# Wide attention of a fused two-layer network: mixing and output one unit later, mixing ahead of the output

## The chip, the cores and the metric

One core of one Trainium2 chip. The metric is the device time of one execution in microseconds (us), the median over several runs.

## What is computed

Two transformer layers on 2048 tokens of width 256 (32 sequences of 64), each with a cross-attention and a feed-forward part behind a layer norm. The third of the four parts is the one that matters here, the wide attention:

```python
q = rmsnorm((hidden @ Wq).reshape(B, 64, 16, 128), gq)     # 256 -> 16 heads of 128
k = rmsnorm((encoder @ Wk).reshape(B, 64, 16, 128), gk)    # 128 -> 16 heads of 128
v = (encoder @ Wv).reshape(B, 64, 16, 128)
attn = softmax(einsum('bqhd,bkhd->bhqk', q, k) / sqrt(128))
out = einsum('bhqk,bkhd->bqhd', attn, v).reshape(B, 64, 2048) @ Wo
x = x + out
```

The kernel folds `Wv` and `Wo` of each head into one 128x256 matrix beforehand. So the probabilities are mixed with the raw context rows (this gives y, 128 wide for each head), and y is multiplied by the folded matrix.

## The kernel before, in words

The four parts run one after another, each as a software pipeline written out by hand for every engine. The helper `pipeline` (L37) takes a list of (lag, stage): in step s it calls each stage, in the order of the list, for the unit s - lag. That order is the order of the instructions in the engine's queue. Two bodies of steps are unrolled, the rest is a loop, and behind it come as many steps as the largest lag, in which only the late stages have a unit left. Between the engines there are only semaphores, counted by units.

In `attention_wide` (L1530) a unit is a tile of 128 tokens (two sequences) and four of the 16 heads: 16 tiles, 64 units, eight to a body. Each unit passes these stages:

- `project` (L1706), TensorE: keys (3 matmuls of 512 columns, L1713) and queries (6, L1720), each product in high and low parts of fp32r. ScalarE squares them (L1797), VectorE sums (L1850), GpSimd takes the root (L1949), VectorE scales keys and queries (L1866).
- `turn_keys` (L1746), `turn_queries` (L1739): four transposes each, copied out by ScalarE (L1813, L1808).
- `scores` (L1702): 8 small fp32 matmuls. VectorE takes the maximum and subtracts it (the shift, L1843), ScalarE the exponential (L1791), VectorE the sum (L1855) and its inverse (L1858), GpSimd scales (L1942).
- `turn_probs` (L1731): two transposes, copied by ScalarE (`copy_probs`, L1803) to the buffer `pt`.
- `mix` (L1758): four fp32 matmuls, contraction over 64 rows, of `pt` with the context rows, to the PSUM buffer `y_ps`. ScalarE copies the high part to `y` (`y_high`, L1818), VectorE makes the low part (`y_low`, L1874).
- `output` (L1769): 12 matmuls of 256 columns, which sum over the four units of a tile in `o_ps`. After the fourth VectorE adds the residual (L1926) and SyncE stores the tile.

Once in four units (one tile) TensorE also turns the normalised x (`turn_x`, L1780), which ScalarE and VectorE split into a high (L1826) and a low part (L1917); `turn_probs` of the same step waits for the latter, as both use the PSUM buffer `t_ps`. VectorE adds the two experts' rows and normalises x once a tile as well.

The stages of the mixing have these lags: `turn_probs` 11, `output` 12, `mix` 11, in TensorE's list in this order. `y` lies in a stretch of the expert weights' buffer (so the profile's rows call it e_weights), which is free in this part. `y_ps` and `pt` are single.

SyncE's queue counts tiles: for tile t it loads x, stores the middle x of tile t-1, stores the result of tile t-3 once its residual is added, and loads the residual and the context rows of tile t-1.

Of the kernel before, what the change touches and what calls it, by code (L numbers as in the profile page):

```python
# [16 lines left out]
P = 128  # L17
TOKENS = 2048
DIM = 256
DK = DIM // P  # L20
CDIM = 128
SEQ = 64
# [39 lines left out]
def wait(eng, sem, count):  # L62

    if not isinstance(count, int) or count > 0:
        eng.wait_ge(sem, count)
# [22 lines left out]
def f32(ap):  # L88
    return ap.bitcast(F32)
# [1440 lines left out]
def attention_wide(nc, x_mid, x_out, ctx_v, ctxt_v, w, gq_v, gk_v, ident, minus_half, spare):  # L1530
# [6 lines left out]
    QUAD = 4  # L1537
# [4 lines left out]
    PAIRS = QUAD // 2  # L1542
# [3 lines left out]
    with ExitStack() as stack:  # L1546
        x_in, ys, slot, share = (KEPT[n] for n in ("x", "rows", "slot", "share"))

        def sb(name, shape, dt=F32):
            if name in KEPT["places"]:  # L1550
                return KEPT["places"][name]
            return stack.enter_context(nc.sbuf_tensor("w_" + name, shape, dt))
# [3 lines left out]
        def sem(name):  # L1556
            return layer_semaphore(nc, stack, held, "w_" + name)

        def bank(name, shape):
            return stack.enter_context(nc.psum_tensor("w_" + name, shape, F32))  # L1560
# [9 lines left out]
        rows = sb("rows", [P, 2, 2, DIM])  # L1570
# [27 lines left out]
        psums = sb("psums", [P, QUAD])  # L1598
        rsums = sb("rsums", [P, QUAD])
        pn = sb("pn", [P, 2, QUAD, SEQ])  # L1600
        pt = sb("pt", [P, PAIRS, P])
        y = spare[:, 0:2 * QUAD * P].rearrange("p (a h n) -> p a h n", a=2, h=QUAD)

        def y_by_bank(part):

            return y[:, part].rearrange("p (a c) n -> p c a n", c=2)

        q_ps = bank("q_ps", [P, QW])
        k_ps = bank("k_ps", [P, QW])
# [2 lines left out]
        t_ps = bank("t_ps", [P, 512])  # L1612
        y_ps = bank("y_ps", [P, 2, 2 * PAIRS, P])
        o_ps = bank("o_ps", [P, 512])
# [22 lines left out]
        pt_made, pt_out, y_made, y_hi, y_lo, o_made, res_made = (sem(n) for n in (  # L1637
            "pt_made", "pt_out", "y_made", "y_hi", "y_lo", "o_made", "res_made"))

        def tile_of(u):  # L1640

            return u.j * 2 + u.m // NQ, u.m // NQ, u.m % NQ
# [3 lines left out]
        def count(u, i):  # L1646

            return u.n * 2 + i + 1

        with nc.Block() as block:  # L1650
# [43 lines left out]
            def _(pe):  # L1694
# [54 lines left out]
                def mix(u):  # L1749
                    t, s, q = tile_of(u)  # L1750
                    if q == 0:
                        pe.wait_ge(cdup_in[s], 32 * (u.j + 1))
                    pe.wait_ge(pt_out, u.n + 1)
                    wait(pe, y_lo, u.n)
                    for b in range(2):
                        for par in range(2):
                            rows = slice(par * SEQ, (par + 1) * SEQ)
                            mm = pe.matmul(y_ps[:, par, 0:PAIRS, b * SEQ:(b + 1) * SEQ], cdup[rows, s, b, :],  # L1758
                                           pt[rows, :, b * SEQ:(b + 1) * SEQ], start=True, stop=True)
                    mm.then_inc(y_made, 1)  # L1760

                def output(u):
                    t, s, q = tile_of(u)
                    pe.wait_ge(y_lo, u.n + 1)
                    if q == 0:
                        wait(pe, res_made, t)
                    for h in range(QUAD):
                        for a, b in ((0, 0), (1, 0), (0, 1)):
                            mm = pe.matmul(o_ps[:, 0:DIM], y[:, a, h, :], w.product(b, q * QUAD + h),  # L1769
                                           start=(q + h + a + b == 0), stop=(q == NQ - 1 and h == QUAD - 1 and b == 1))  # L1770
                    mm.then_inc(o_made, 1)

                def turn_x(u):
# [5 lines left out]
                    for k in range(DK):  # L1779
                        mm = pe.transpose(t_ps[:, k * P:(k + 1) * P], xn[:, k * P:(k + 1) * P], ident[:])  # L1780
                    mm.then_inc(xnt_made, 1)

                pipeline(pe, UNITS, PER, [(8, project), (7, turn_x), (9, turn_keys), (10, scores), (11, turn_probs),
                                          (9, turn_queries), (12, output), (11, mix)], 2)

            @block.scalar
            def _(act):
                def exps(u):
                    act.wait_ge(shift_made, u.n + 1)
                    wait(act, pn_made, u.n)  # L1790
                    act.activation(probs[:], shifted[:], ACT.Exp).then_inc(exp_made, 1)  # L1791

                def square(u):
                    for i, (ready, ps) in enumerate(((k_made, k_ps), (q_made, q_ps))):
                        act.wait_ge(ready, u.n + 1)
                        wait(act, ssq_made, count(u, i) - 2)
                        act.activation(squares[:, i, :, 0:HD], ps[:].rearrange("p (h d) -> p h d", h=QUAD), ACT.Square,  # L1797
                                       scale=float(HD) ** -0.5).then_inc(sq_made, 1)

                def copy_probs(u):  # L1800
                    act.wait_ge(pt_made, u.n + 1)
                    wait(act, y_made, u.n)
                    act.copy(pt[:].rearrange("p a n -> p (a n)"), t_ps[:, 0:PAIRS * P]).then_inc(pt_out, 1)  # L1803

                def copy_queries(u):
                    act.wait_ge(t_made, count(u, QUERY))
                    wait(act, s_made, u.n - 1)
                    act.activation(qt[:, u.m % 2], turn_ps[:], ACT.Copy, scale=gains[:, 2:3]).then_inc(qt_out, 1)  # L1808

                def copy_keys(u):  # L1810
                    act.wait_ge(t_made, count(u, KEY))
                    wait(act, s_made, u.n - 1)
                    act.copy(kt[:, u.m % 2], turn_ps[:]).then_inc(kt_out, 1)  # L1813

                def y_high(u):
                    act.wait_ge(y_made, u.n + 1)
                    wait(act, o_made, u.n)
                    act.copy(y_by_bank(0), y_ps[:, :, 0:PAIRS, :]).then_inc(y_hi, 1)  # L1818

                def x_high(u):  # L1820
                    t, s, q = tile_of(u)
                    if q != 0:
                        return
                    act.wait_ge(xnt_made, t + 1)
                    wait(act, q_made, t * NQ)
                    act.copy(xnt[:, 0], t_ps[:, 0:DIM].rearrange("p (k n) -> p k n", k=DK)).then_inc(xnt_hi, 1)  # L1826

                act.wait_ge(gain_made, 1)
                act.wait_ge(made, 1)
                pipeline(act, UNITS, PER, [(8, square), (7, x_high), (9, copy_keys), (11, copy_probs),  # L1830
                                           (9, copy_queries), (11, y_high), (10, exps)], 2)

            @block.vector
            def _(dve):
# [36 lines left out]

                def y_low(u):
                    dve.wait_ge(y_hi, u.n + 1)
                    dve.tensor_tensor(y_by_bank(1), y_ps[:, :, 0:PAIRS, :], f32(y_by_bank(0)), ALU.subtract).then_inc(y_lo, 1)  # L1874

                def add_expert(i):
                    def add(u):
# [42 lines left out]
                def add_residual(u):  # L1920
                    t, s, q = tile_of(u)
                    if q != NQ - 1:
# [9 lines left out]
                pipeline(dve, UNITS, PER, [(8, sum_squares(KEY)), (7, x_low), (8, sum_squares(QUERY)),  # L1932
                                           (3, add_expert(0)), (4, add_expert(1)), (5, layer_norm), (6, layer_norm_apply),
                                           (8, normalise(KEY)), (10, maxima), (8, normalise(QUERY)), (10, shift),
                                           (11, y_low), (10, sum_probs), (12, add_residual)], 2)

            @block.gpsimd
            def _(pool):
# [431 lines left out]
```

## Time and profile before

| what | us |
|---|---|
| median of 3 runs | 899.67 |
| lowest, highest | 897.57, 904.63 |
| the profiled execution, its own time | 897.77 |
| its span from first to last instruction | 896.1 |
| wide attention, first mixing to last output | 388.7 to 793.0 |

The profile is one execution. On a row of the timeline the first number is the start, the second the duration; a matmul's duration includes its passage through the array, so the time that a group takes of TensorE is read from its start to the start of the next group. The wait in square brackets is idle time before the instruction, with what ended it.

### The profile page before, as it was taken

How to read it: one execution, taken by the hardware profiler on the slowest of the kernel's cores; microseconds unless marked ns; L12 is line 12 of the kernel's file. 1: busy time of each engine (PE TensorE's matmuls, PEld its weight loads, DVE VectorE, ACT ScalarE, POOL GpSimd, SP SyncE). 2: the span in 40 equal slices, each digit the busy share in tenths (PEclk: the TensorE clock that was granted, in tenths of full speed). 3: DMA queues.
4: the chain of work that ended last, by engine and by line, in shares of the span. 5: the costliest groups of instructions: out<-in, count | busy, mean ns of one | idle time of the engine just before them, and what ended most of it. 6: DMA issues, size and time to landing. Idle time of an engine off the chain costs nothing. (4 is left out here: it accounts for less than half of the span.)

```text
span 896.1 us, 21920 instructions
## 1 busy us (share of the span) xinstructions
PE 755.3 (84%) x6612; PEld 639.5 (71%) x6612; DVE 634.8 (71%) x1487; ACT 523.0 (58%) x1188; POOL 494.4 (55%) x746
## 2 busy tenths in 40 slices
PE   0588787538699995599999999999999999769997
PEld 0567676437487884378888888888888888657886
DVE  5489998447557673477887878888878887537884
ACT  3578887337379673255555556555555565426664
POOL 6268886640177793455555555555655553216664
PEclk9999998755599998699999999999999999989999
DMA  3722111078023332201011111110111110001221
GB/s 97 182 80 64 56 38 38 25 253 316 25 83 94 106 98 71 74 28 46 28 36 38 38 44 38 44 44 27 34 38 38 44 31 19 8 30 60 76 71 53
DMA packets 59296, 58.50 MB, mean 65 GB/s; under 512 B 14458, under 2 KB 55806, under 8 KB 58466
## 3 DMA queue, kind: packets, MB, share of 16 engines
q1 hardware_dynamic: 55826, 48.42, 17.1%
q0 software_dynamic: 3408, 9.31, 3.6%
q8 instruction: 32, 0.52, 0.2%
q14 instruction: 30, 0.25, 0.1%
HBM read 42.11 MB, written 15.60 MB: 64 GB/s over the span
## 5 line engine op out<-in xcount | busy, mean ns | idle before, releaser
L1949 POOL TENSOR_TENSOR w_rnorm<-w_ssq,minus_half 128x4 f32<-128x4 f32 x128 | 129.2, 1020 | 17.2 <-DVE w_ssq L1850 15.4
L1942 POOL TENSOR_TENSOR w_pn<-w_probs,w_rsums 128x256 f32<-128x256 f32 x64 | 39.2, 613 | 169.5 <-DVE w_rsums L1858 169.5
L1769 PE MATMUL w_o_ps<-w_weights,e_weights 128*128 128x256 f32 x768 | 108.1, 291 | 1.4 <-DVE e_weights L1874 1.4
L1720 PE MATMUL w_q_ps<-w_weights,w_xnt 128*128 128x512 f32 x384 | 103.4, 405 | 0.1
L1850 DVE TENSOR_REDUCE w_ssq<-w_squares 128x4 f32<-128x516 f32 x128 | 87.6, 688 | 18.8 <-ACT w_squares L1797 16.5
L1769 PEld LDWEIGHTS w_o_ps<-w_weights,e_weights 128*128 128x128 f32 x768 | 96.6, 192 | 1.6 <-DVE e_weights L1874 1.6
L1818 ACT CAST e_weights<-w_y_ps 128x512 fp32r<-128x512 f32 x64 | 37.7, 589 | 90.0 <-PE w_y_ps L1758 89.9
L1720 PEld LDWEIGHTS w_q_ps<-w_weights,w_xnt 128*128 128x128 f32 x384 | 72.4, 192 | 21.2 <-DVE w_qn L1866 4.1
L1874 DVE TENSOR_TENSOR e_weights<-w_y_ps,e_weights 128x512 fp32r<-128x512 f32 x64 | 44.1, 690 | 37.9 <-ACT e_weights L1818 37.4
L1713 PE MATMUL w_k_ps<-w_weights,w_cts 128*128 128x512 f32 x192 | 62.3, 433 | 4.8 <-DVE w_kn L1866 3.9
L1797 ACT ACTIVATE w_squares<-w_q_ps 128x512 f32<-128x512 f32 x64 | 38.3, 598 | 45.6 <-PE w_q_ps L1720 45.6
L1451 POOL DMA_INDIRECT e_xb<-normed_scratch,e_source x39 | 38.4, 985 | 47.4 <-DVE e_source L1335 35.2
L1866 DVE TENSOR_TENSOR w_kn<-w_k_ps,w_rnorm 128x512 f32<-128x512 f32 x64 | 44.2, 690 | 26.0 <-POOL w_rnorm L1949 25.0
L1020 PE MATMUL e_wide_ps<-e_weights,e_xbt 128*128 x234 | 49.2, 346 | 3.5 <-issue 1.7
L1808 ACT ACTIVATE w_qt<-w_turn_ps,w_gains 128x512 f32<-128x512 f32 x64 | 44.1, 689 | 6.5 <-PE w_turn_ps L1739 1.6
L650 POOL TENSOR_TENSOR n_pn<-n_probs,n_rsums 128x768 f32<-128x768 f32 (+1 forms) x32 | 32.8, 1047 | 27.2 <-DVE n_rsums L611 27.2
L1758 PE MATMUL w_y_ps<-w_pt,w_cdup 64*128 64x128 f32 x512 | 46.2, 299 | 0.1
L1020 PEld LDWEIGHTS e_wide_ps<-e_weights,e_xbt 128*128 128x128 f32 x234 | 37.6, 191 | 11.3 <-issue 10.7
L1866 DVE TENSOR_TENSOR w_qn<-w_q_ps,w_rnorm 128x512 f32<-128x512 f32 x64 | 44.1, 690 | 0.7 <-POOL w_rnorm L1949 0.6
L1702 PE MATMUL w_s_ps<-w_kt,w_qt 128*64 128x64 f32 x1024 | 43.9, 228 | 0.0
L1713 PEld LDWEIGHTS w_k_ps<-w_weights,w_cts 128*128 128x128 f32 x192 | 31.4, 190 | 16.5 <-DVE w_kn L1866 4.6
L1702 PEld LDWEIGHTS w_s_ps<-w_kt,w_qt 128*64 128x64 f32 x1024 | 35.0, 137 | 10.6 <-issue 10.5
(265 smaller groups left out, 2027.7 us busy)
## 6 DMA issues: line engine op xcount, KB each, us to landing
rows_scratch<-e_yb SPq DMA_DIRECT2D x39, 128.0 KB
n_xt<-in_x_dram SPq DMA_DIRECT2D x16, 128.0 KB, 2.4
n_xres<-in_x_dram SPq DMA_DIRECT2D x16, 128.0 KB, 2.1
x_scratch<-n_xres SPq DMA_DIRECT2D x16, 128.0 KB, 1.7
w_weights_raw<-in_w_wo_dram SPq DMA_DIRECT2D x1, 2048.0 KB, 13.6
w_weights_raw<-in_w_wq_dram SPq DMA_DIRECT2D x1, 2048.0 KB, 13.5
normed_scratch<-ternary SPq DMA_DIRECT2D x4, 512.0 KB, 13.1
w_xt<-x_scratch SPq DMA_DIRECT2D x16, 128.0 KB, 2.1
```

Source lines behind the costliest of these rows:

```text
L1020: mm = pe.matmul(wide_ps[s % 2][:, 0:GU], xbt[:, s % 2, a, k, :], w1[:, b, bass.ds(expert_of[s], 1), k * GU:(k + 1) * GU].rearrange("p e n ...
L1702: mm = pe.matmul(s_ps[half, h, :], qt[:, u.m % 2, h, half], kt[:, u.m % 2, h, half], start=True, stop=True)
L1713: mm = pe.matmul(k_ps[:], cts[:, s, a, :], wk[:, b, cols], start=(a + b == 0), stop=(b == 1))
L1720: mm = pe.matmul(q_ps[:], xnt[:, a, k, :], wq[:, b, k, cols], start=(a + b + k == 0), stop=(b == 1 and k == DK - 1))
L1758: mm = pe.matmul(y_ps[:, par, 0:PAIRS, b * SEQ:(b + 1) * SEQ], cdup[rows, s, b, :], pt[rows, :, b * SEQ:(b + 1) * SEQ], start=True, stop=True)
L1769: mm = pe.matmul(o_ps[:, 0:DIM], y[:, a, h, :], w.product(b, q * QUAD + h), start=(q + h + a + b == 0), stop=(q == NQ - 1 and h == QUAD - ...
L1808: act.activation(qt[:, u.m % 2], turn_ps[:], ACT.Copy, scale=gains[:, 2:3]).then_inc(qt_out, 1)
L1850: dve.tensor_reduce(ssq[:, i, :], squares[:, i], X, ALU.add).then_inc(ssq_made, 1)
L1866: dve.tensor_tensor(out[:, u.m % 2, :].rearrange("p (h d) -> p h d", h=QUAD), ps[:].rearrange("p (h d) -> p h d", h=QUAD), rnorm[:, i, :, ...
L1874: dve.tensor_tensor(y_by_bank(1), y_ps[:, :, 0:PAIRS, :], f32(y_by_bank(0)), ALU.subtract).then_inc(y_lo, 1)
L1942: pool.tensor_tensor(pn[:, u.m % 2], probs[:], rsums[:, :, None].to_broadcast([P, QUAD, SEQ]), ALU.mult).then_inc(pn_made, 1)
L1949: pool.tensor_tensor(rnorm[:, i, :], ssq[:, i, :], minus_half[:].to_broadcast([P, QUAD]), ALU.pow).then_inc(rnorm_made, 1)
```

## The change

`pt` and `y` get two buffers each, used by the parity of the unit. The copies into them wait for the reader two units back instead of one. `mix` goes from lag 11 to 12 and `output` from 12 to 13, with `y_high`, `y_low` and the addition of the residual one step later too; in TensorE's list `mix` now stands ahead of `output`.

```diff
-        pt = sb("pt", [P, PAIRS, P])
-        y = spare[:, 0:2 * QUAD * P].rearrange("p (a h n) -> p a h n", a=2, h=QUAD)
+        pt = sb("pt", [P, 2, PAIRS, P])
+        y = spare[:, 0:4 * QUAD * P].rearrange("p (s a h n) -> p s a h n", s=2, a=2, h=QUAD)
...
                 pipeline(pe, UNITS, PER, [(8, project), (7, turn_x), (9, turn_keys), (10, scores), (11, turn_probs),
-                                          (9, turn_queries), (12, output), (11, mix)], 2)
+                                          (9, turn_queries), (12, mix), (13, output)], 2)
...
                 def copy_probs(u):
                     act.wait_ge(pt_made, u.n + 1)
-                    wait(act, y_made, u.n)
-                    act.copy(pt[:].rearrange("p a n -> p (a n)"), t_ps[:, 0:PAIRS * P]).then_inc(pt_out, 1)
+                    wait(act, y_made, u.n - 1)
+                    act.copy(pt[:, u.m % 2].rearrange("p a n -> p (a n)"), t_ps[:, 0:PAIRS * P]).then_inc(pt_out, 1)
...
                 def y_high(u):
                     act.wait_ge(y_made, u.n + 1)
-                    wait(act, o_made, u.n)
-                    act.copy(y_by_bank(0), y_ps[:, :, 0:PAIRS, :]).then_inc(y_hi, 1)
+                    wait(act, o_made, u.n - 1)
+                    act.copy(y_by_bank(u.m % 2, 0), y_ps[:, :, 0:PAIRS, :]).then_inc(y_hi, 1)
...
                 pipeline(act, UNITS, PER, [(8, square), (7, x_high), (9, copy_keys), (11, copy_probs),
-                                           (9, copy_queries), (11, y_high), (10, exps)], 2)
+                                           (9, copy_queries), (12, y_high), (10, exps)], 2)
...
                                            (8, normalise(KEY)), (10, maxima), (8, normalise(QUERY)), (10, shift),
-                                           (11, y_low), (10, sum_probs), (12, add_residual)], 2)
+                                           (12, y_low), (10, sum_probs), (13, add_residual)], 2)
```

The operands of `mix`, `output` and `y_low` take the buffer `u.m % 2` in the same way.

## Rows read from the trace of the kernel before

**Rows 1.** The page, busy us (share of the span), instructions.

```profile
PE 755.3 (84%) x6612; PEld 639.5 (71%) x6612; DVE 634.8 (71%) x1487; ACT 523.0 (58%) x1188; POOL 494.4 (55%) x746
```

**Rows 2.** Windows: steady part and a late stretch; columns in the first line.

```profile
core 0: us, PE busy (x) PEld busy (x) DVE busy (x) ACT busy (x) POOL busy (x), PEclk, DMA share, GB/s
389.90:765.99 376.09, 373.36 (x3274) 312.77 (x3274) 300.27 (x631) 218.81 (x427) 207.00 (x286) 1.00 0.12 35
...
786.00:790.00 4.00, 3.91 (x22) 3.49 (x22) 0.00 (x0) 0.41 (x2) 0.00 (x0) 0.57 0.01 2
```

**Rows 3.** Waits, 400 to 740 us: who for whom, us in total, times, longest.

```profile
ACT e_weights L1818 <- PE w_y_ps L1758: 73.8, 53, 1.4
...
DVE e_weights L1874 <- ACT e_weights L1818: 19.2, 28, 0.8
...
PEld w_q_ps L1720 <- DVE w_qn L1866: 3.1, 12, 0.3
...
PE w_t_ps L1731 <- DVE w_xnt L1917: 1.6, 7, 0.2
```

**Rows 4.** Timeline of TensorE, one ordinary unit: start us, us, what.

```profile
600.54 0.96 PE L1713 MATMUL w_k_ps<-w_weights,w_cts 128*128 128x512 f32 x3
601.34 1.56 PE L1720 MATMUL w_q_ps<-w_weights,w_xnt 128*128 128x512 f32 x6
602.74 0.60 PE L1746 MATMUL w_turn_ps<-ident,w_kn 128*128 128x128 f32 x4
603.27 0.69 PE L1702 MATMUL w_s_ps<-w_kt,w_qt 128*64 128x64 f32 x16
...
604.16 0.63 PE L1739 MATMUL w_turn_ps<-ident,w_qn 128*128 128x128 f32 x4
604.55 1.67 PE L1769 MATMUL w_o_ps<-w_weights,e_weights 128*128 128x256 f32 x12
606.14 0.72 PE L1758 MATMUL w_y_ps<-w_pt,w_cdup 64*128 64x128 f32 x8
606.79 0.96 PE L1713 MATMUL w_k_ps<-w_weights,w_cts 128*128 128x512 f32 x3
```

**Rows 5.** Timeline of ScalarE beside it: copy of the queries, high copy.

```profile
604.83 0.69 ACT L1808 ACTIVATE w_qt<-w_turn_ps,w_gains 128x512 f32<-128x512 f32 x1
606.91 0.59 ACT L1818 CAST e_weights<-w_y_ps 128x512 fp32r<-128x512 f32 x1 [1.39 <-PE w_y_ps L1758]
```

**Rows 6.** Timeline of TensorE, a unit that also turns x.

```profile
587.44 0.96 PE L1713 MATMUL w_k_ps<-w_weights,w_cts 128*128 128x512 f32 x3
588.28 1.66 PE L1720 MATMUL w_q_ps<-w_weights,w_xnt 128*128 128x512 f32 x6
589.77 0.38 PE L1780 MATMUL w_t_ps<-ident,w_xn 128*128 128x128 f32 x2
```

**Rows 7.** Timeline, the unit of the first output and the next.

```profile
395.17 0.69 DVE L1866 TENSOR_TENSOR w_qn<-w_q_ps,w_rnorm 128x512 f32<-128x512 f32 x1
...
396.40 0.96 PE L1713 MATMUL w_k_ps<-w_weights,w_cts 128*128 128x512 f32 x3
```

**Rows 8.** Timeline, the drain behind the last projection (765.99).

```profile
771.50 0.42 DVE L1843 TENSOR_TENSOR w_shifted<-w_s_ps,w_smax 128x256 f32<-128x256 f32 x1
...
780.67 0.44 PE L1731 MATMUL w_t_ps<-ident,w_pn 128*128 128x128 f32 x2 [2.10 <-POOL w_pn L1942]
...
782.47 0.71 PE L1758 MATMUL w_y_ps<-w_pt,w_cdup 64*128 64x128 f32 x8
...
783.85 0.69 DVE L1874 TENSOR_TENSOR e_weights<-w_y_ps,e_weights 128x512 fp32r<-128x512 f32 x1 [3.05 <-ACT e_weights L1818]
...
785.90 0.44 PE L1731 MATMUL w_t_ps<-ident,w_pn 128*128 128x128 f32 x2 [2.71 <-POOL w_pn L1942]
786.09 2.78 PE L1769 MATMUL w_o_ps<-w_weights,e_weights 128*128 128x256 f32 x12
788.80 1.11 PE L1758 MATMUL w_y_ps<-w_pt,w_cdup 64*128 64x128 f32 x8
...
791.32 1.69 PE L1769 MATMUL w_o_ps<-w_weights,e_weights 128*128 128x256 f32 x12 [1.42 <-DVE e_weights L1874]
```

More of the change, by code:

```diff
@@ L1600, in attention_wide, with y_by_bank @@
         pn = sb("pn", [P, 2, QUAD, SEQ])
-        pt = sb("pt", [P, PAIRS, P])
-        y = spare[:, 0:2 * QUAD * P].rearrange("p (a h n) -> p a h n", a=2, h=QUAD)
-        def y_by_bank(part):
-            return y[:, part].rearrange("p (a c) n -> p c a n", c=2)
+        pt = sb("pt", [P, 2, PAIRS, P])
+        y = spare[:, 0:4 * QUAD * P].rearrange("p (s a h n) -> p s a h n", s=2, a=2, h=QUAD)
+        def y_by_bank(buffer, part):
+            return y[:, buffer, part].rearrange("p (a c) n -> p c a n", c=2)
         q_ps = bank("q_ps", [P, QW])
@@ L1758, in mix @@
                             mm = pe.matmul(y_ps[:, par, 0:PAIRS, b * SEQ:(b + 1) * SEQ], cdup[rows, s, b, :],
-                                           pt[rows, :, b * SEQ:(b + 1) * SEQ], start=True, stop=True)
+                                           pt[rows, u.m % 2, :, b * SEQ:(b + 1) * SEQ], start=True, stop=True)
                     mm.then_inc(y_made, 1)
@@ L1768, in output @@
                         for a, b in ((0, 0), (1, 0), (0, 1)):
-                            mm = pe.matmul(o_ps[:, 0:DIM], y[:, a, h, :], w.product(b, q * QUAD + h),
+                            mm = pe.matmul(o_ps[:, 0:DIM], y[:, u.m % 2, a, h, :], w.product(b, q * QUAD + h),
                                            start=(q + h + a + b == 0), stop=(q == NQ - 1 and h == QUAD - 1 and b == 1))
@@ L1873, in y_low @@
                     dve.wait_ge(y_hi, u.n + 1)
-                    dve.tensor_tensor(y_by_bank(1), y_ps[:, :, 0:PAIRS, :], f32(y_by_bank(0)), ALU.subtract).then_inc(y_lo, 1)
+                    dve.tensor_tensor(y_by_bank(u.m % 2, 1), y_ps[:, :, 0:PAIRS, :], f32(y_by_bank(u.m % 2, 0)), ALU.subtract).then_inc(y_lo, 1)
                 def add_expert(i):
```

## The prediction, made before the changed kernel was run

> **What bounds the kernel now.** I read the page first: TensorE is busy 84% of the span, more than any other engine [rows 1]. Then the windows by stage. The wide attention's steady part, from 389.9 to 765.99 us, is 376.09 us, and TensorE is busy in 373.36 of them at full granted clock; VectorE has 300.27, ScalarE 218.81 [rows 2]. Then the waits inside that part: ScalarE waits 73.8 us for the mixing (53 times, 1.4 us at the longest), and VectorE 19.2 us for ScalarE's copy of the mixed context, but neither wait is TensorE's. TensorE's own waits on others are small: 3.1 us of weight loads for the normalised queries, 1.6 us for the low part of the turned x [rows 3]. So ask of each edit what it does to TensorE's order and to the few places where TensorE is late, not what wait it takes off ScalarE.
>
> One ordinary unit, read start to start on TensorE [rows 4]: keys projected 0.80, queries projected 1.40, keys turned 0.53, then scores, turned probabilities and turned queries until the output begins at 604.55, output 1.59, mixing 0.65, and the next unit begins at 606.79, 6.25 after 600.54. Every group starts where the one before lets it.
>
> **The change, part by part.**
>
> *The two buffers and the looser counts.* No instruction is added or resized. The copies of the probabilities and of the mixed context wait for the reader two units back instead of one. In the present order those readers are done anyway: ScalarE's long wait before the high copy is for the mixing of the same unit (1.39 us [rows 5]), not for a free buffer. What the buffers do is make the later lag legal. Cost 0, from below too: no wait of TensorE stands on them. The PSUM bank of the mixed context stays single. Its reader must end before the next mixing; the high copy starts 0.77 after a mixing starts (606.14 to 606.91 [rows 4, 5]), the low part follows 0.62 later and lasts some 0.7, so the bank is free some 2.1 us after the mixing starts, of a period of 6.25.
>
> *ScalarE and VectorE, steady part.* Mixing now starts where the output did, 1.59 earlier in the step (604.55), on probabilities copied a whole unit before. The high copy could start at 605.32, but stands behind the copy of the queries, which runs 604.83 to 605.52 [rows 5]. It then starts at about 605.5 instead of 606.9. The exponentials queued behind it wait for the shift alone, and VectorE's low part goes right behind the shift. All of that comes 0.5 to 0.7 us earlier against TensorE. TensorE gains only where it was waiting on this chain: in every second tile the unit that also turns x runs keys 0.84 and queries 1.49 (587.44, 588.28, 589.77 [rows 6]), 2.33 where an ordinary unit needs 2.20. The queries' wait is for VectorE's normalised queries, and that goes back through GpSimd's root and probability scaling to the low part held by ScalarE's wait. 8 such units by 0.13 give **1.0 us**. Behind it nothing new comes late: GpSimd's scaling moves forward by the same 0.7. The other wait of these units, for the low part of x [rows 3], is a chain of its own (queries projected, squared, x copied, x low), all of the same step, and stays.
>
> *TensorE's order.* Before: turned queries, output, mixing, keys. After: turned queries, mixing, output, keys. The same groups; what can change is the price at borders, where the array's shape changes (the mixing has 64-row operands, its neighbours 128 rows). Prices from rows 4: four turned keys take 0.53 when scores of another shape follow, and the turned queries, also four and followed by the same shape, 0.39 (604.16 to 604.55), so a change ahead costs 0.14. Keys behind the mixing take 0.80 where half of the queries' 1.40 is 0.70, so coming out of a change costs 0.10. After the change the turned queries take on the 0.14 and the keys lose the 0.10; the output, which has the one before it now and no longer the other behind it, gains 0.10 and loses 0.14. The sum is 0. Since the output's own prices are not shown, the bounds are a gain of 0.14 + 0.10 - 0.14 = 0.10 and a loss of 0.14 + 0.10 - 0.10 = 0.14 per unit, over 64 units -6.4 to +9.0 us. I take 0: each order enters and leaves the small shape twice, scores included.
> The Trainium skill has a rule here (TensorEngine Tiling (Array Packing), Key Properties): changing the tiling mode, not just the tile, drains the engine. The 0.14 above agrees with it; by it the price depends on how many changes there are, two around the mixing before and after, and the sum stays.
>
> *Fill.* The first mixing moves from the unit that starts at 383.6 to the next, where TensorE waits for VectorE's keys anyway, so that yields nothing. In that next unit the first output (1.60) drops out. The following keys would start at 394.8, but the queries must wait until VectorE has normalised the last ones, 395.17 + 0.69 = 395.86 [rows 7]. They start at about 395.95 and not at 396.40 + 0.80 = 397.20, 1.25 earlier; with a slower restart **1.2 us** are left. From then on all units start 1.2 earlier.
>
> *Drain.* Here the order of ScalarE's queue counts, because no projection covers it. Unit numbers run to 63. Before, a drain step is 785.90 - 780.67 = 5.23: turned probabilities and the output of the unit before (1.80 to 782.47), then the mixing, whose copy holds back the next exponentials: 3.43 from mixing start to the next turned probabilities. After, the mixing directly follows the turned probabilities (0.27), so a step is 0.27 + 3.43 = 3.70, and the outputs fall into TensorE's idle time. In numbers, on the old clock of 765.99: the shift of 771.50 lasts 0.42, the low part follows at 771.9, and 2.05 after it (as from 783.85 to 785.90) come the turned probabilities of unit 61, at 774.0 [rows 8]. Turned queries from 774.2, mixing 60 at 774.6; its copy waits for ScalarE's copy of these queries, which starts 0.67 after them and lasts 0.69, until 775.6; low part 776.2; turned probabilities 62 at 778.25. Mixing 61 at 778.5, turned probabilities 63 at 781.95, mixing 62 at 782.2. Now the longer lag is paid, two groups more behind the last probabilities: output 61 to 784.45, mixing 63 to 785.1, output 62 to 786.7. The low part of unit 63 starts 1.39 after mixing 63 and ends at 786.5, so output 63 starts at 786.7 instead of 791.32: **4.6 us**. In the old drain 1.1 us go to the clock at the first of the slow groups: the output at 786.09 took 2.78 and not 1.68, in a window with a granted clock of 0.57 [rows 2, 8], behind an idle stretch of 2.71; the mixing behind it took 1.11 and not 0.71. After the change the longest idle stretch is from the end of output 60 to 781.95, 1.2, so I expect the upper level (2.4 GHz) throughout.
>
> *SyncE and GpSimd.* No DMA is added. The store of a tile waits for its residual, now a unit (6.25) later, and behind it on SyncE's queue stand the residual load, the context load for the mixing and the next tile's x load. The mixing's need moves by the same unit. The x load is issued after the step 4t+4 instead of 4t+3 and used in step 4t+7: three units, 18.8 us, left. Were that cover gone, VectorE's first expert sum would be late and every tile a transfer later. The residual addition on VectorE leaves the crowded unit that holds x's low part and an expert sum, and has no one queued close behind.
>
> *Sum.* 1.0 + 1.2 + 4.6 = 6.8. The profiled execution took 897.77 (span 896.1): 891.0 after. It lies 1.9 below the median of 899.67; from the median, 899.67 - 6.8 = **892.9**.
>
> **Rivals.**
> A, slower: the border from the small shape into the output, whose matmuls are short, isn't paid once but costs the upper bound, 0.14 per unit. Place: between mixing and output in each of 64 units; it decides from 6.8 / 64 = 0.11 on. Time 899.67 - 6.8 + 9.0 = 901.9. For: the keys' 512-column matmuls can hide a weight load that 256-column ones may not. Against: the output starts without any extra behind the queries today.
> B, the drain keeps its pace: something else than the mixing (the shift, the scores) holds the exponentials, a step stays 5.23 and one output and mixing (2.25) come on top: 899.67 - 2.2 + 2.25 = 899.7. Against: in the drain the low part follows the mixing (782.47 to 783.85) at 1.38, the pace of the copy alone, and everything up to the probabilities at 785.90 follows from there [rows 8].
> C, more is won: the x wait goes too, because all of ScalarE is earlier. That wait is 0.2 at its longest on TensorE [rows 3], once in each of 16 tiles, 3.2: 889.7. Against: ScalarE waits for the queries before it squares them, so it wasn't late.
> By the Trainium skill (Perfetto Trace Analysis, Identifying the Most-Contended Engine), busy matmuls say little of TensorE's headroom and busy weight loads more. The latter are 312.77 / 376.09 = 83% here, and if that 17% were waiting, 63 us would be open; the starts in rows 4 speak against it.
> D, the drain still falls to the lower level (1.2 GHz): two outputs at 2.78 instead of 1.68 give back 2.2: 895.1.
>
> **Chances.** Forecast 0.50, A 0.12, B 0.13, C 0.12, D 0.13. The forecast's own range is 890 to 896, for the spread of the runs. The range of 8 in 10 takes in B and D, a part of C and A's nearer half: 887.5 to 901. A measurement here can tell about 1% (9 us) from no change. Faster by that needs under 890.7: C and the forecast's low edge, 0.22. Slower by that needs over 908.7: beyond A, 0.03. Within: 0.75.
>
> **What would show it.** The ordinary unit stays 6.25 from keys to keys, with mixing 0.65 ahead of an output of about 1.55 and keys of 0.70, the turned queries at about 0.53. ScalarE's wait before the high copy goes from 1.39 to nothing in the steady part; VectorE's before the low part goes too. Units that turn x are all alike, 6.7. Drain steps are 3.7 apart and the last output follows the last keys projection by 20.7 and not 25.3. The forecast is wrong if the ordinary unit is not 6.25 (A), if drain steps stay above 5 (B), or if the last outputs run at 2.8 (D).

## The result, and the profile after

The changed kernel took 891.67 us, the median of 4 runs (888.97 to 892.91), against 899.8 for the kernel before (4 runs). The ratio is 0.9904, with a 95% interval of 0.9881 to 0.9928: 6.5 to 10.7 us faster. The forecast was 892.9 in a range of 887.5 to 901.0.

The profiled execution took 892.38 us, with a span of 890.6. It is 5.5 shorter than the span before, and yet the wide attention itself won 6.9, because its first keys projection started 1.48 later (367.29 instead of 365.81), in stages that the change does not touch. So I compare inside the stage. A row's start is rounded to 0.01 us, so a difference of two rows can be 0.01 off. First the windows of the changed kernel (columns in the first line; the second row is from the seventh keys projection to the last).

```profile
core 0: us, PE busy (x) PEld busy (x) DVE busy (x) ACT busy (x) POOL busy (x), PEclk, DMA share, GB/s
391.38:765.32 373.94, 371.21 (x3261) 310.16 (x3262) 295.01 (x631) 223.16 (x428) 211.53 (x286) 1.00 0.12 36
...
403.06:765.32 362.26, 359.58 (x3165) 301.20 (x3164) 284.71 (x608) 215.89 (x414) 205.08 (x275) 1.00 0.12 36
```

TensorE is as full as before [rows 2]; the same 57 periods that take 362.26 here took 363.34 before (402.65 to 765.99). The waits from 400 to 740 us:

```profile
DVE w_ssq L1850 <- ACT w_squares L1797: 46.2, 94, 0.7
ACT w_probs L1791 <- DVE w_shifted L1843: 42.0, 54, 1.0
```

The two rows on the mixed context in [rows 3] are gone, ScalarE's 73.8 and VectorE's 19.2, and so is the wait of weight loads for the normalised queries, 3.1. ScalarE now waits for the shift, and VectorE for the squares; of TensorE's own waits on other engines only those for the low part of x (1.6 us, as before) and 1.2 us of weight loads for the copied probabilities are in the list. An ordinary unit on TensorE's timeline, which answers to [rows 4]:

```profile
600.30 0.86 PE L1713 MATMUL w_k_ps<-w_weights,w_cts 128*128 128x512 f32 x3
601.00 1.56 PE L1720 MATMUL w_q_ps<-w_weights,w_xnt 128*128 128x512 f32 x6
602.39 0.60 PE L1746 MATMUL w_turn_ps<-ident,w_kn 128*128 128x128 f32 x4
602.92 0.69 PE L1702 MATMUL w_s_ps<-w_kt,w_qt 128*64 128x64 f32 x16
603.54 0.44 PE L1731 MATMUL w_t_ps<-ident,w_pn 128*128 128x128 f32 x2
603.81 0.63 PE L1739 MATMUL w_turn_ps<-ident,w_qn 128*128 128x128 f32 x4
604.37 0.72 PE L1758 MATMUL w_y_ps<-w_pt,w_cdup 64*128 64x128 f32 x8
605.01 1.69 PE L1769 MATMUL w_o_ps<-w_weights,e_weights 128*128 128x256 f32 x12
606.54 0.86 PE L1713 MATMUL w_k_ps<-w_weights,w_cts 128*128 128x512 f32 x3
```

Read start to start: keys 0.70 (0.80 before), turned queries 0.56 (0.39), output 1.53 (1.59), mixing 0.64; the period is 6.24, as before. ScalarE's timeline beside it shows no bracket behind the copy, where [rows 5] had 1.39:

```profile
604.48 0.69 ACT L1808 ACTIVATE w_qt<-w_turn_ps,w_gains 128x512 f32<-128x512 f32 x1
605.13 0.59 ACT L1818 CAST e_weights<-w_y_ps 128x512 fp32r<-128x512 f32 x1
```

The unit that turns x, in answer to [rows 6], runs keys 0.70 and queries 1.40 (587.33, 588.03, 589.43), so 2.10 in place of 2.33; of the 0.23 only 0.13 is a wait that went, the other 0.10 is the keys' border, which costs elsewhere in the unit now. The wait for the low part of x is still there (0.23 on the last row):

```profile
587.33 0.86 PE L1713 MATMUL w_k_ps<-w_weights,w_cts 128*128 128x512 f32 x3
588.03 1.56 PE L1720 MATMUL w_q_ps<-w_weights,w_xnt 128*128 128x512 f32 x6
589.43 0.38 PE L1780 MATMUL w_t_ps<-ident,w_xn 128*128 128x128 f32 x2
...
591.09 0.41 PE L1731 MATMUL w_t_ps<-ident,w_pn 128*128 128x128 f32 x2 [0.23 <-DVE w_xnt L1917]
```

The fill, which answers to [rows 7]: between the fifth and the sixth keys projection there is no output any more, 5.08 us instead of 6.50. The period behind it takes 6.60 instead of 6.25 (396.46 to 403.06), which gives 0.35 back.

```profile
391.38 0.94 PE L1713 MATMUL w_k_ps<-w_weights,w_cts 128*128 128x512 f32 x3 [1.26 <-DVE w_kn L1866]
...
396.46 0.96 PE L1713 MATMUL w_k_ps<-w_weights,w_cts 128*128 128x512 f32 x3
```

And the drain, for [rows 8]; the last keys projection started at 765.32:

```profile
773.10 0.44 PE L1731 MATMUL w_t_ps<-ident,w_pn 128*128 128x128 f32 x2 [0.31 <-POOL w_pn L1942]
...
777.33 0.44 PE L1731 MATMUL w_t_ps<-ident,w_pn 128*128 128x128 f32 x2 [0.47 <-POOL w_pn L1942]
...
777.69 0.72 PE L1758 MATMUL w_y_ps<-w_pt,w_cdup 64*128 64x128 f32 x8
...
778.34 1.70 PE L1769 MATMUL w_o_ps<-w_weights,e_weights 128*128 128x256 f32 x12
...
781.12 0.44 PE L1731 MATMUL w_t_ps<-ident,w_pn 128*128 128x128 f32 x2 [1.09 <-POOL w_pn L1942]
...
784.40 3.18 PE L1769 MATMUL w_o_ps<-w_weights,e_weights 128*128 128x256 f32 x24
...
787.62 0.42 DVE L1926 TENSOR_TENSOR w_xres<-w_o_ps,w_xres 128x256 f32<-128x256 f32 x1 [1.79 <-PE w_o_ps L1769]
```

Turned probabilities are 3.79 apart (777.33 to 781.12) and no longer 5.23; TensorE's idle stretch ahead of them is 1.09 at most, against 2.71; the last two outputs stand together (24 matmuls in 3.18). The mean granted clock from the last keys projection on is 1.00, against 0.94 before. From the last keys projection to the last residual addition it is 22.30; before it was 27.06 (765.99 to 793.05).

All distances of this kind for all kernels run, from the timelines (us; A: fourth to seventh keys projection, the fill around the first mixing and output; B: seventh to last, 57 periods in the steady state; C: last keys projection to last residual addition):

| kernel | A | B | C | ratio to before, interval |
|---|---|---|---|---|
| before | 19.02 | 363.34 | 27.06 | |
| changed | 17.94 | 362.27 | 22.29 | 0.9904 (0.9881 to 0.9928) |
| e1 buffers only | 19.02 | 363.33 | 27.06 | 1.0007 (0.9990 to 1.0023) |
| e2 exponentials first | 19.03 | 362.49 | 21.44 | 0.9918 (0.9895 to 0.9942) |
| e3 output ahead | 17.83 | 363.40 | 32.31 | 1.0052 (1.0033 to 1.0071) |
| e4 one buffer of probabilities | 18.02 | 362.29 | 24.44 | 0.9940 (0.9920 to 0.9960) |
| e5 one buffer of mixed context | 17.94 | 366.32 | 33.27 | 1.0112 (1.0087 to 1.0137) |
| e6 changed, exponentials first | 17.93 | 362.25 | 20.95 | 0.9901 (0.9883 to 0.9918) |
| e7 mixing by the scores | 17.70 | 346.51 | 21.64 | 0.9718 (0.9701 to 0.9735) |
| e8 e6 and e7 together | 17.70 | 346.86 | 21.70 | 0.9744 (0.9727 to 0.9761) |
| e9 mixing ahead of turned queries | 17.85 | 358.73 | 23.43 | 0.9903 (0.9873 to 0.9932) |
| e10 mixing in two halves | 18.33 | 380.61 | 23.00 | 1.0124 (1.0096 to 1.0153) |
| e11 single buffers, other order | 17.61 | 373.43 | 32.81 | 1.0176 (1.0150 to 1.0203) |
| e12 e7 with one buffer of probabilities | 17.70 | 346.51 | 21.66 | 0.9742 (0.9716 to 0.9767) |

The change won 1.08 + 1.07 + 4.77 = 6.9 us.

### The profile page after: what moved, and what is told of

Read it like the earlier page. It is cut to its first block and busy times, and to the rows that moved or that the text cites. A ratio compares the mean times of both kernels' runs of the same rounds, so it can differ in the third digit from the quotient of the medians.

```text
span 890.6 us, 21948 instructions
## 1 busy us (share of the span) xinstructions
PE 756.4 (85%) x6612; PEld 639.4 (72%) x6612; DVE 630.0 (71%) x1487; ACT 527.0 (59%) x1188; POOL 498.8 (56%) x746
## 5 line engine op out<-in xcount | busy, mean ns | idle before, releaser
L1949 POOL TENSOR_TENSOR w_rnorm<-w_ssq,minus_half 128x4 f32<-128x4 f32 x128 | 133.4, 1046 | 38.1 <-DVE w_ssq L1850 33.9
L1797 ACT ACTIVATE w_squares<-w_k_ps 128x512 f32<-128x512 f32 x64 | 38.4, 600 | 41.0 <-PE w_k_ps L1713 41.0
L1713 PE MATMUL w_k_ps<-w_weights,w_cts 128*128 128x512 f32 x192 | 56.2, 401 | 5.6 <-DVE w_kn L1866 4.7
L1791 ACT ACTIVATE w_probs<-w_shifted 128x256 f32<-128x256 f32 x64 | 26.8, 418 | 47.6 <-DVE w_shifted L1843 47.6
```

Source lines behind the costliest of these rows:

```text
L1713: mm = pe.matmul(k_ps[:], cts[:, s, a, :], wk[:, b, cols], start=(a + b == 0), stop=(b == 1))
L1949: pool.tensor_tensor(rnorm[:, i, :], ssq[:, i, :], minus_half[:].to_broadcast([P, QUAD]), ALU.pow).then_inc(rnorm_made, 1)
```

## The experiments

**e1, the buffers alone.** The changed kernel with the old lags and the old order:

```diff
-                                          (9, turn_queries), (12, mix), (13, output)], 2)
+                                          (9, turn_queries), (12, output), (11, mix)], 2)
...
-                                           (9, copy_queries), (12, y_high), (10, exps)], 2)
+                                           (9, copy_queries), (11, y_high), (10, exps)], 2)
...
-                                           (12, y_low), (10, sum_probs), (13, add_residual)], 2)
+                                           (11, y_low), (10, sum_probs), (12, add_residual)], 2)
```

> The change's two buffers and looser counts, but lags and order of before. My theory (the buffers by themselves do nothing, no wait stands on them): 0 us against before, ratio 0.998 to 1.002; the ordinary unit 6.25 us, the drain steps 5.2 apart. Rival (part of the gain is the looser waits): 2 us or more of the measured 8 come back, ratio 0.998 or less.

Ratio 1.0007, and all three distances are those of before to 0.01. The copy's wait is unchanged as well:

```profile
ACT e_weights L1818 <- PE w_y_ps L1758: 73.8, 53, 1.4
```

The buffers and the looser counts do nothing by themselves.

**e2, only the order of two queues.** The kernel before, with the exponentials ahead of the copy:

```diff
-                                           (9, copy_queries), (11, y_high), (10, exps)], 2)
+                                           (9, copy_queries), (10, exps), (11, y_high)], 2)
...
-                                           (11, y_low), (10, sum_probs), (12, add_residual)], 2)
+                                           (10, sum_probs), (11, y_low), (12, add_residual)], 2)
```

> The kernel before, its buffers, lags and TensorE order untouched; only ScalarE takes the exponentials ahead of the high copy, and VectorE the sum of the probabilities ahead of the low part. My theory (in the drain and in the units that turn x the loss is that the exponentials stand behind a copy that waits for the mixing): the waits for the normalised queries go (1.0 us) and the drain shortens by some 5 us, since the last outputs then run at the full clock; no gain in the fill. Together 5 to 7 us, ratio 0.992 to 0.995. Rival (what counts is that the outputs fall out of TensorE's path to the mixing, by the lag): 1 us at most, ratio 0.998 or more, drain steps stay above 5.

893.12 us, ratio 0.9918. The steady part won 0.85 and the drain 5.62, the fill nothing. TensorE's timeline in the drain (last keys projection at 767.24):

```profile
778.58 0.44 PE L1731 MATMUL w_t_ps<-ident,w_pn 128*128 128x128 f32 x2
779.44 1.70 PE L1769 MATMUL w_o_ps<-w_weights,e_weights 128*128 128x256 f32 x12 [0.43 <-DVE e_weights L1874]
781.07 0.72 PE L1758 MATMUL w_y_ps<-w_pt,w_cdup 64*128 64x128 f32 x8
782.18 0.44 PE L1731 MATMUL w_t_ps<-ident,w_pn 128*128 128x128 f32 x2 [0.39 <-POOL w_pn L1942]
```

Turned probabilities are 3.60 apart, in TensorE's old order. So what the drain and the query waits lost before was the place of the exponentials behind a copy that waits for the mixing. Two pairs of swapped entries, without a buffer and without a lag, give 6.5 of the 6.9 us of the change; only the fill (1.1) needs the later lag. The outputs stay at 1.7 here, so the drain's 5.62 contain what the lower clock level had cost before.

**e3, the lags without the new order.**

```diff
-                                          (9, turn_queries), (12, mix), (13, output)], 2)
+                                          (9, turn_queries), (13, output), (12, mix)], 2)
```

> The changed kernel with lags and buffers as changed, but the output ahead of the mixing in TensorE's list, as before. My theory (the place of the mixing in the list decides, as it sets when ScalarE's copy can go): the drain steps stay 5.2 apart and one more output and mixing come on top, against a gain in the fill; about -1 to +2 us against before, ratio 0.999 to 1.003. Rival (the lag alone gives the gain): as the changed kernel, ratio 0.99.

Ratio 1.0052, slower than my upper end. The fill wins its 1.2 as the lag predicts, the steady part nothing, but the drain costs 5.25 more than before. I had counted the extra output and mixing at 2.25. The extra step takes 3.74 (the last two outputs start at 794.10 and 797.84), because the last output waits 1.41 for the low part behind the last mixing. The other 1.5 is a step that now has an output at the lower clock level (1.2 GHz):

```profile
781.95 0.62 PE L1731 MATMUL w_t_ps<-ident,w_pn 128*128 128x128 f32 x2 [2.10 <-POOL w_pn L1942]
782.22 2.91 PE L1769 MATMUL w_o_ps<-w_weights,e_weights 128*128 128x256 f32 x12
785.06 0.90 PE L1758 MATMUL w_y_ps<-w_pt,w_cdup 64*128 64x128 f32 x8
788.67 0.53 PE L1731 MATMUL w_t_ps<-ident,w_pn 128*128 128x128 f32 x2 [2.71 <-POOL w_pn L1942]
788.86 2.90 PE L1769 MATMUL w_o_ps<-w_weights,e_weights 128*128 128x256 f32 x12
```

Two outputs run at 2.9 instead of 1.67, where the old kernel had one. The first of them stands between two sets of turned probabilities, which are 6.72 apart, where the old kernel had 5.23; the mean granted clock from 781 to 785 us was 0.63. The lag without the new order makes the kernel slower.

**e4 and e5, one buffer each.** In e4 `pt` is single and its copy waits `wait(act, y_made, u.n)`; in e5 `y` is single and its copy waits `wait(act, o_made, u.n)`; the order is the changed one.

> The changed kernel with a single buffer of turned probabilities: the copy of unit n waits until the mixing of unit n-1, which now stands behind it in the step. My theory: no deadlock and TensorE keeps 6.25 us in an ordinary unit, but ScalarE stands at the copy for about 1.2 us a unit, so the copy of the queries, the high copy and the exponentials come later: the 1.0 us of the query waits is lost and the drain step grows by the copies that then stand between, to about 5: 2 to 4 us slower than the changed kernel, ratio to before 0.993 to 0.997. Rival (the second buffer isn't needed): as the changed kernel within 1 us, ratio 0.990.

> The changed kernel with a single buffer of mixed context: the high copy of unit n waits for the output of unit n-1, which stands behind the mixing of unit n in TensorE's list. My theory: in the steady part ScalarE waits as long as before (about 1.4 us a unit) and TensorE still keeps 6.25; the query waits come back (1 us or more), and in the drain the output is again in the chain of the exponentials, steps of 5.3 or more, with the extra step on top: 5 to 9 us slower than the changed kernel, ratio to before 0.996 to 1.003. Rival (the second buffer isn't needed): as the changed kernel within 1 us, ratio 0.990.

e4: 894.61 us, ratio 0.9940, about 3 us over the changed kernel. The total was as expected, the places were not all: the drain lost 2.15, but the steady part nothing (362.29), so the query waits did not come back. e5: 908.84 us, ratio 1.0112, well past my range. Its steady part lost 4.05 and its drain 11. The waits from 400 to 740 us show the first:

```profile
ACT e_weights L1818 <- PE w_o_ps L1769: 86.6, 53, 1.6
...
PEld w_q_ps L1720 <- DVE w_qn L1866: 5.7, 13, 0.5
```

ScalarE's copy now waits for the output, 1.6 at the longest and not the 1.4 of before, and the query waits came back in every tile (13 in this stretch) and larger. In the drain two outputs stand at the lower level again (2.69 and 2.60, with mean granted clocks of 0.57 and 0.59 around them). In this order the kernel without the second buffer of the mixed context is slower than the one before; that of the probabilities gives 2.2 of the 6.9.

**e6, the changed kernel with the exponentials first** (the two swaps of e2, on top).

> The changed kernel, and also the exponentials ahead of the high copy and the sum of the probabilities ahead of the low part. My theory: the waits in the steady part are gone already, so nothing there; in the drain TensorE no longer waits 1.1 us for the last probabilities: 1 to 1.5 us faster than the changed kernel, ratio to before about 0.989. Rival (the drain is bound elsewhere by now): the same as the changed kernel to 0.3 us in the traces' distance from the last keys projection to the last output.

890.09 us, ratio 0.9901; the drain is 20.95 in place of 22.29, 1.34 less, and nothing else moved. The interval of the whole is too wide to tell it from the changed kernel; the distance in the traces does.

**e7, the mixing beside the scores.**

```diff
                 pipeline(pe, UNITS, PER, [(8, project), (7, turn_x), (9, turn_keys), (10, scores), (11, turn_probs),
-                                          (9, turn_queries), (12, mix), (13, output)], 2)
...
+                pipeline(pe, UNITS, PER, [(8, project), (7, turn_x), (9, turn_keys), (10, scores), (12, mix), (11, turn_probs),
+                                          (9, turn_queries), (13, output)], 2)
```

> The changed kernel with the mixing directly behind the scores in TensorE's list, so that the two small shapes stand side by side and the mixing no longer has neighbours of full shape on both sides. My theory (each change of shape between neighbours costs 0.1 to 0.2 us): one change fewer in each unit, an ordinary unit of 6.25 falls to 6.05 to 6.15 us, 6 to 12 us over 64 units; and the wait for the low part of x in 16 units, 0.2 to 0.3 each, is filled with the mixing, 3 to 5 us more. 10 to 16 us faster than the changed kernel, ratio to before 0.973 to 0.982. Rival (the cost is of the mixing itself, wherever it stands): an ordinary unit stays 6.25 and only the x wait goes, 3 to 5 us, ratio 0.985 to 0.988.

873.81 us, ratio 0.9718: 26 us faster than before and 18 faster than the changed kernel, the fastest of all kernels here. TensorE's timeline, one ordinary unit:

```profile
522.49 0.86 PE L1713 MATMUL w_k_ps<-w_weights,w_cts 128*128 128x512 f32 x3
...
525.11 0.69 PE L1702 MATMUL w_s_ps<-w_kt,w_qt 128*64 128x64 f32 x16
525.73 0.72 PE L1758 MATMUL w_y_ps<-w_pt,w_cdup 64*128 64x128 f32 x8
526.37 0.44 PE L1731 MATMUL w_t_ps<-ident,w_pn 128*128 128x128 f32 x2
526.64 0.60 PE L1739 MATMUL w_turn_ps<-ident,w_qn 128*128 128x128 f32 x4
527.00 1.67 PE L1769 MATMUL w_o_ps<-w_weights,e_weights 128*128 128x256 f32 x12
528.51 0.86 PE L1713 MATMUL w_k_ps<-w_weights,w_cts 128*128 128x512 f32 x3
```

The period is 6.02 and not 6.24: turned queries at 0.36 and output at 1.51, with the mixing still 0.64. In the units that turn x the mixing fills the wait for the low part; they take 6.24 and no longer 6.65 to 6.75. That is 15.8 us in the steady part, beyond my upper end for the ordinary unit.

**e8, e6 and e7 together.**

> Both of the two kernels before it in this list: mixing by the scores, and the exponentials ahead of the high copy. My theory: the gains add up, as one is in every unit and the other in the drain: 1 us faster than with the mixing by the scores alone. Rival: with TensorE's unit shorter VectorE and ScalarE become late, and the order of their queues counts in the steady part too: 3 us or more apart from it, either way.

876.1 us, 2.3 over e7, and neither expectation fits: the drain is the same (21.70), the steady part 0.35 longer. The remaining 2 us lie ahead of the stage (its first keys projection at 367.41 against 365.52). The drain gains nothing because one wait takes the place of another. In e7 the exponentials still stand directly behind the copy (760.33, then 760.80, with no wait of their own), and in e8 the last two sets of turned probabilities are 3.26 apart and not 3.41. But the copy now comes later, and TensorE's mixings in the drain wait for the low part, 0.49, 0.45, 0.75 and 0.34 us, where in e7 only the last two wait, 0.33 and 0.34.

**e9 and e10, how dear a change of shape is.** e9 puts the mixing between turned probabilities and turned queries, with as many changes of shape as in the changed kernel. e10 cuts the mixing in two halves of two matmuls, one on either side of the turned queries.

```diff
-                                          (9, turn_queries), (12, mix), (13, output)], 2)
+                                          (12, mix), (9, turn_queries), (13, output)], 2)
...
+                                          (12, mix(0)), (9, turn_queries), (12, mix(1)), (13, output)], 2)
```

> The changed kernel with the mixing between the turned probabilities and the turned queries. My theory (the number of changes of shape in a unit counts, and it is four here as before): the ordinary unit stays 6.25 us to 0.03, units that turn x 6.65 to 6.75, time within 2 us of the changed kernel, ratio to before 0.988 to 0.993. Rival (it's the company of the turned queries, two groups of short matmuls, that counts): the ordinary unit moves by 0.1 us or more, 6 us in all.

> The changed kernel with the mixing cut in two halves (the same four matmuls): two between the turned probabilities and the turned queries, two behind the turned queries. My theory (a change of shape has a price of its own): six changes a unit in place of four; by the 0.23 us that the mixing by the scores saved with one change fewer, two more cost 0.3 to 0.46, the ordinary unit is 6.55 to 6.7 us, 19 to 29 us over the changed kernel, ratio to before 1.012 to 1.023. Rival (the saving came from the scores and the mixing being alike, or from less waiting): the ordinary unit stays below 6.4, under 10 us.

e9: 890.58 us, the ordinary unit 6.18. My theory had said 6.25 to 0.03, the rival 0.1 or more; it is between. The same number of changes does not give the same time to 0.01: other neighbours moved the unit by 0.07. e10: 910.81 us, ratio 1.0124, the ordinary unit 6.56:

```profile
532.44 0.44 PE L1731 MATMUL w_t_ps<-ident,w_pn 128*128 128x128 f32 x2
532.80 0.49 PE L1758 MATMUL w_y_ps<-w_pt,w_cdup 64*128 64x128 f32 x4
533.23 0.66 PE L1739 MATMUL w_turn_ps<-ident,w_qn 128*128 128x128 f32 x4
533.81 0.49 PE L1758 MATMUL w_y_ps<-w_pt,w_cdup 64*128 64x128 f32 x4
534.24 1.68 PE L1771 MATMUL w_o_ps<-w_weights,e_weights 128*128 128x256 f32 x12
```

The same matmuls, but two changes more than in e9, cost 0.38 a unit: the mixing takes 0.43 + 0.43 against 0.64 in one piece, and the turned queries between the halves 0.58 against 0.41 in e9. That is 0.19 for each change. One change fewer, e7 against e9, gives 0.16. One thing these runs do not separate: scores and mixing are the groups of small shape and also the only groups of plain fp32 products (two instructions for each matmul, x16 for 8 and x8 for 4), so a change of shape is nearly always a change of that kind too. The one border between the two, in e7, speaks for the shape: the scores take 0.62 ahead of the mixing (525.11 to 525.73), as much as ahead of the turned probabilities in the changed kernel (602.92 to 603.54). It is one comparison and not a test.
The Trainium skill's rule (TensorEngine Tiling (Array Packing), Key Properties), that a change of the tiling mode drains TensorE, agrees with these numbers.

**e11, single buffers in an order that allows them.** The kernel before, with lags 12 and 13:

```diff
-                                          (9, turn_queries), (12, output), (11, mix)], 2)
...
+                pipeline(pe, UNITS, PER, [(8, project), (7, turn_x), (9, turn_keys), (13, output), (10, scores), (12, mix),
+                                          (11, turn_probs), (9, turn_queries)], 2)
```

> The kernel before with its single buffers, mixing at lag 12 and output at 13, and in TensorE's list the output ahead of the scores and the mixing right behind them, so that every reader stands ahead of the writer that waits for it. My theory (the second buffers only serve the order of the list, the steady gain is the shapes'): an ordinary unit of 6.02 to 6.1 us and 6.24 where x is turned, as with two buffers; the drain is longer, since the output stands ahead of the mixing in it: 2 to 6 us slower than with the mixing by the scores and two buffers, ratio to before 0.973 to 0.979. Rival (the buffers are needed for the pace): waits of TensorE for keys or queries come back and the ordinary unit is over 6.15.

915.74 us, ratio 1.0176. My theory missed, and of the rival's two parts both came: the waits are back and the unit is over 6.15. But it is not the missing buffers that the trace names. Units take mostly 6.2 to 6.85 (the steady part 373.43), as TensorE waits for VectorE, by the waits from 400 to 740 us:

```profile
ACT w_pt L1803 <- PE w_t_ps L1731: 134.0, 52, 3.2
...
PE w_k_ps L1713 <- DVE w_kn L1866: 6.7, 13, 0.6
PE w_o_ps L1769 <- DVE w_xres L1926: 6.0, 12, 0.5
```

The turned probabilities, now at the end of TensorE's unit, hold ScalarE for 3.2 us; the copy, the exponentials and all of VectorE come later for it, and with the output in the middle of the unit the residual isn't added in time. At the end of the part, where no further tile is prepared, single units do run at 6.02 with single buffers (758.09 to 764.11 between keys projections). So the place in the list counts; whether single buffers would do in some other order stays open.

**e12, e7 with one buffer of probabilities.** The edits of e7 and e4.

> Mixing directly behind the scores with lags as changed, but one buffer of turned probabilities. My theory: the mixing of unit n-1 now stands ahead of the turning of unit n, so the copy never waits for it: the same time as with two buffers within 1 us, ratio to before 0.971 to 0.973, and the same drain. Rival (the second buffer works by something else, as the spacing of the copies): 2 us or more slower.

876.92 us, 3.1 over e7, and so outside my 1 us. But the steady part (346.51) and the drain (21.66) are e7's to 0.02. The spans are 3.5 apart (875.6 and 872.1), and all of it lies ahead of them: 1.9 ahead of the stage (367.46 against 365.52) and 1.6 in its first three units, before any probabilities are turned. Those three units ran at a mean granted clock of 0.59 in e12 and 0.78 in e7. e6, with two buffers, has the same slow start (19.24 us at 0.59, against 19.27 and 0.59 in e12). By the places that it touches, the second buffer does nothing in this order.

## Why the prediction was right

The mechanism was the forecast's: the exponentials behind a copy that waits for the mixing set the pace of the drain, and e2 shows it by moving them alone. Each term of the sum against the trace:

- **Fill, 1.2 forecast.** 1.08 measured. e3, with the lag and the old order, has 1.19; e2, without the lag, none.
- **Query waits, 1.0 forecast.** 1.07 measured in all of the steady part. That they come from the place of the exponentials is as argued: e2 alone gives 0.85. The agreement in size is partly luck. The forecast took 8 units at 0.13. In the 57 periods measured there are 6 such units, which went from 6.85 to 6.87 down to 6.72 to 6.75, 0.8 together; the other units that turn x went from 6.67 to 6.69 down to 6.65, some 0.2 together, which was not forecast. They are also not all alike, as forecast, but 6.65 and 6.72 in turn.
- **Drain, 4.6 forecast.** 4.77 measured. A step of 3.79 was forecast as 3.70: turned probabilities in front of the mixing take 0.36 (777.33 to 777.69), since they too end in a change of shape, not 0.27. Against it the turned probabilities of unit 61 came 7.78 behind the last keys projection and not 8.0; the two misses partly cancel. From the mixing to the next turned probabilities it is 3.43 (777.69 to 781.12), as forecast. The upper clock level held, as forecast.
- **TensorE's order, 0 forecast.** 6.25 before, 6.24 after. The parts: turned queries +0.17 (+0.14 forecast), keys -0.10 (-0.10), output -0.06 (-0.04), mixing -0.01 (0). Rival A, 0.14 per unit, did not come.
- **The buffers, 0 forecast.** e1: 0.
- **Rival B** fell with the 3.79, **D** with the output at 1.69, **C** with the wait for x of 0.23, which stayed.

The sum inside the stage was 6.8 forecast and 6.9 measured. The medians differ by 8.1, with an interval of 6.5 to 10.7, which holds it; what is over does not come from this stage by any row here. What lies ahead of it moves by more (its start is at 364.75 to 368.31 in the kernels here).

Where the working was too narrow: I said that the buffers make the later lag legal and that TensorE gains where it waits, and did not say that most of the gain needs neither buffers nor lag. e2 has 6.5 of the 6.9 us with two swaps. And I set aside the 17% without weight loads because no row showed TensorE waiting, and priced the changes of shape only to show that they cancel. But the same price, 0.14 in each of 64 units, is 9.0 us, so one change fewer would be worth more than all of what this change does.

## What to carry to other kernels

When an engine's queue is in order, ask of each instruction that waits what stands behind it: here moving the independent instruction ahead gave nearly as much (6.5 us of 6.9) as buffers, lags and a new order. Where no projection covers them, the steps of a drain run at the pace of that chain, and a late lag is paid there. On a full TensorE count the changes between shapes in the order of the list, and try groups of small shape side by side: that one move gave more here than the whole change, 15.8 us in the steady part, the filled wait for x included.

## What the runs showed of the hardware

- A change of shape between neighbouring groups of matmuls cost 0.16 (e7 against e9) to 0.19 us (e10 against e9). With the same number of changes but other neighbours the unit moved by 0.07 (the changed kernel against e9).
- In the kernel before, idle stretches of 1.51 and 2.10 us (the latter ends at 780.67 [rows 8]) left the clock in the drain at its upper level: the output at 780.86 took 1.68. In e3 it fell with idle stretches of the same 1.51 and 2.10, and the output behind them took 2.91. What tells them apart, no row here shows. In e3 the window of the second such output had a granted clock of 0.57:

```profile
788.50:792.50 4.00, 3.83 (x22) 3.60 (x22) 0.00 (x0) 0.37 (x1) 0.11 (x1) 0.57 0.00 0
```

- The start of the stage moved between 364.75 and 368.31 us among kernels that are the same up to it. The granted clock goes with it, if not strictly: its mean over the first 364 us is 0.86 in the kernel before and in e7 (starts 365.81 and 365.52), 0.84 in e2 and e5 (368.31 and 368.28), and 0.85 in the others (364.75 to 368.26). Differences of 3 us in a total, as between e7 and e12, come from there. Distances in the steady part repeat to 0.01 where the edit does not touch it (e1, e12).
- TensorE's matmul row was full in e7 at 346.50 of 346.50 us, and 373.36 of 376.09 before [rows 2], for the same work. The share of the weight loads was 86% against 83%:

```profile
400.89:747.39 346.50, 346.50 (x3165) 299.61 (x3164) 285.29 (x609) 209.18 (x414) 202.17 (x275) 1.00 0.13 38
```

By the Trainium skill (Perfetto Trace Analysis, Identifying the Most-Contended Engine) busy weight loads say more of the headroom than busy matmuls do. The prediction set the 17% aside, as nothing waited; e7 took 15.8 us out of them, so this trace agrees with the rule.
